# A ViT tower's second pass: convolution as tap-scaled projections on TensorE, and a gated expert mixture summed in PSUM

## Chip, cores and metric

One Trainium2 chip, one core. The metric is the device time of one execution in microseconds (us); lower is better. Values are compared as medians of several executions. "Half clock" and "full clock" below mean TensorE at 1.2 and at 2.4 GHz.

## What is computed

A tower of two layers over 32 images of 38 tokens, 192 features (D). Layer 0 has a state-space scan and a top-2 of 8 mixture of feed-forward experts; layer 1, which the change touches, has this:

```python
h = x @ down_W + down_b                      # 192 -> 96
for p in "fb":                               # forward and backward direction
    xs, z = split(h @ in_W, 2)               # 96 -> 2 * 192
    xc = silu(conv1d(xs, conv_w, 4 taps, per channel) + conv_b)
    dt, B, C = split(xc @ xproj_W, ...)      # 24, 16, 16
    dt = softplus(dt @ dt_W + dt_b)
    state = exp(-dt * A) * state + dt * xc * B    # over the tokens, 192 x 16 states
    y = (state . C + D * xc) * silu(z);  y = layernorm(y @ out_W)
x = x + (y_f + y_b) @ up_W + up_b
gate = top-2 of softmax(layernorm(x) @ router)    # 8 experts
x = x + sum_e gate[e] * (layernorm(x) @ expert_w[e] + expert_b[e])
```

## The kernel before

The images are cut into 4 groups (g) of 8 images, T = 304 tokens each. Features lie on the partitions: 128 "main" ones in a tile of 304 columns, and the remaining 64 packed as two halves of the tokens in 152 further columns (PK = 456). All of it is fp32.

The program has three stages: the first pass (layer 0's scan, 0 to 395 us), the sorted expert blocks (to 579 us), and the **second pass** (579 us to the end), the only one that the change alters in more than a few set-up instructions. `second_pass` (L404) lays out the second pass on each engine by hand as a sequence of parts:

- `part_b(None, None, 0)`, then for each group g `part_a(g, tail)` and `part_b(g, tail, nxt)`, and at the end `part_a(None, 3)` and `part_b(None, 3, None)`. I call them prologue, A0, B0, A1, B1, A2, B2, A3, B3, A-end, B-end.
- A part has 12 steps n (QSTEPS). In each, DVE multiplies B into a slot (`b_product`, L1117) and runs one scan over 2 x 304 columns (L1131), POOL multiplies by C (`product_step`, L652), PE sums over the states (`sum_step`, L1624), ACT takes the exponentials for two steps ahead (L778), and SP reads broadcast rows of 304 KB for dA and for BB from HBM into 4 slots (L542). Part A is the forward direction of group g, part B the backward one.
- Between the steps, at fixed steps that `HOOKS` maps to hooks c = 0 to 7, stands all other work: in part A the end of the previous group (`tail`: gated output, output norm, residual, router, gates) and the start of g's backward direction; in part B the expert mixture of `tail`, the output of g's forward direction, and the start of the next group (`nxt`: combine, layernorm, down-projection, convolution, step sizes). Each engine runs its queue in order, so a hook that waits holds all later steps on that engine.

The start of a direction is a chain: HB (L940, ACT), `project_half` x and z (L1581, PE), copy XS and Silu of z (`in_copies`, L737), `convolve` (L1174, DVE: 2 tensor_scalar and 6 scalar_tensor_tensor), Silu (`inputs`, L742), `project_states` and `project_steps` (L1602, L1608), raw steps (L756), `size_of_steps` (L1197), softplus (L765), `steps` (L1202). The memset at L1215 ends it; SP then writes the rows to HBM (`write_rows`) and reads them back before the next part can scan.

The mixture (`second_mixture`, L1383 on DVE and L1816 on PE) works with tokens on the partitions: 12 units of a group, each a product of 102 tokens with two experts' weights (384 columns, main and rest), and two instructions on DVE (L1388) that add gate times product from PSUM into q_ACC. `biases` and `start_sum` come before it, `back` (6 transposes) and `add_mixture` (L1393) after it. In `part_a` PE waits for `final`, which add_mixture of the group before gives, ahead of z's half of `project_half(1, ..)` and of the last `sum_step` of `tail`; DVE's `gated_output(tail, 1)` (L1222) waits for that sum.

## Time and profile before

| | us |
|---|---|
| median of 3 runs | 1198.69 (1198.34 to 1205.08) |
| the profiled execution, whole | 1201.87 |
| its span in the profile, first to last instruction | 1200.2 |
| second pass in it (from 579) | 621.2 |
| mean granted TensorE clock | 0.759 of full |

The profiled execution lies 3.2 us above the median, and 1.7 us of it lie outside its span. The numbers of the trace are of this execution alone. A row of the timeline gives start, duration, engine, line, output and inputs, count, and in brackets the engine's idle time before it and what ended that.

### The profile page before, as it was taken

Reading aid. Unit: us, or ns where it says so; the run is one execution under the profiler, and the core shown is the slowest. Engines: PE = TensorE matmul, PEld = TensorE weight load, DVE = VectorE, ACT = ScalarE, POOL = GpSimd, SP = SyncE. Lnnn points to the kernel's source line nnn. Section 1 sums busy time; section 2 is a strip of 40 time slices with the busy share of each in tenths; the row PEclk is TensorE's granted clock in tenths of the full one; section 3 lists DMA queues with packets and bytes.
Section 4 is the critical chain, followed back from the end, with each engine's and each line's share of the span. In section 5 each row is a group of like instructions: output and inputs, shape, how many; then the busy total and the mean of one; then the engine's idle time right before and its main releaser. Section 6 shows DMA issues by size and latency. Waiting matters only on the chain.

```text
span 1200.2 us, 11266 instructions
## 1 busy us (share of the span) xinstructions
PE 808.2 (67%) x3554; PEld 558.2 (47%) x3554; DVE 756.1 (63%) x1144; ACT 466.0 (39%) x857; POOL 416.5 (35%) x276
## 2 busy tenths in 40 slices
PE   4877867768653399998462667566866586757657
PEld 2533535435232389888331344444554454435423
DVE  3099898897993111111114884789877997699724
ACT  1345354354311032222034535472626464653130
POOL 0039455556664200000201643363235433225300
PEclk9777888877555599999756666676967698778857
DMA  9400000000000466777105664555454553546300
GB/s 342 184 30 1 32 7 8 17 1 24 2 1 25 134 199 225 231 218 226 54 9 128 157 158 113 141 140 141 125 129 120 149 125 85 147 120 163 75 0 8
DMA packets 52933, 125.71 MB, mean 105 GB/s; under 512 B 9215, under 2 KB 19782, under 8 KB 52630
## 3 DMA queue, kind: packets, MB, share of 16 engines
q1 hardware_dynamic: 48246, 118.57, 34.8%
q0 software_dynamic: 4496, 6.55, 2.2%
q8 instruction: 22, 0.36, 0.1%
q14 instruction: 25, 0.20, 0.1%
q10 hardware_dynamic: 144, 0.02, 0.0%
HBM read 106.98 MB, written 18.10 MB: 104 GB/s over the span
## 4 chain that ended last, share of the span: by engine, by line
DVE 36%; PE 32%; ACT 8%; DMA 8%; issue 8%; POOL 5%; SPq 2%; DVEq 0%; POOLq 0%; ACTq 0%
PE PS L1499 32%; DVE ST L1131 6%; DVE ST L1100 6%; DMA WXB<-ex_b 5%; DVE BB L1097 3%; DVE BB L1093 2%; DVE BB L1117 2%; DMA BB<-rows_d 2%; ACT L698 1%; POOL PR L652 1%; DVE q_ACC L1388 1%; POOL slots_d L615 1%; DMA CR<-c 1%; DVE PR L1109 1%; POOL q_TM L586 1%
## 5 line engine op out<-in xcount | busy, mean ns | idle before, releaser
L1499 PE MATMUL PS<-PR,CM 128*128 128x152 f32 (+1 forms) x512 | 159.9, 467 | 101.0 <-POOL PR L652 99.9
L1499 PEld LDWEIGHTS PS<-PR,CM 128*128 128x128 f32 x512 | 115.2, 264 | 139.2 <-POOL PR L652 114.1
L1131 DVE TENSOR_TENSOR_SCAN ST<-dA,BB 128x608 f32<-128x608 f32 x96 | 154.5, 1616 | 4.6 <-POOL PR L652 4.6
L652 POOL TENSOR_TENSOR PR<-ST,q_V 128x608 f32<-128x608 f32 x48 | 81.9, 1713 | 181.5 <-DVE ST L1131 165.8
L778 ACT ACTIVATE dA<-dA,negA 128x304 f32<-128x304 f32 x192 | 93.3, 539 | 124.3 <-DMA BB<-rows_d 124.0
L652 POOL TENSOR_TENSOR PR<-ST,p_V 128x608 f32<-128x608 f32 x48 | 84.2, 1758 | 151.9 <-DVE ST L1131 122.5
L1499 PE MATMUL PS<-p_S,SEL 128*64 128x152 bf16 (+1 forms) x576 | 82.9, 318 | 73.8 <-DVE PR L1109 38.3
L593 POOL TENSOR_TENSOR aP<-dA,p_DL 128x912 f32<-128x912 f32 x32 | 75.3, 2355 | 140.1 <-DVE q_UP L1158 75.6
L877 ACT ACTIVATE HID<-PS,WX 128x128 f32<-128x128 f32 x162 | 47.6, 365 | 137.6 <-PE PS L1499 137.6
L1499 PEld LDWEIGHTS PS<-p_S,SEL 128*64 128x64 bf16 (+1 forms) x576 | 30.2, 120 | 132.8 <-issue 48.7
L1100 DVE TENSOR_TENSOR_SCAN ST<-aP,BB 128x912 f32<-128x912 f32 x32 | 88.3, 2759 | 1.1
L1499 PE MATMUL PS<-XT,WX 128*128 128x128 f32 x324 | 66.4, 287 | 16.4 <-DMA WXB<-ex_b 13.2
L1329 DVE COPY XT<-PS 128x128 f32<-128x128 f32 x27 | 7.9, 292 | 107.7 <-PE PS L1499 107.7
L628 POOL DMA_DIRECT2D outs_d<-xp x27 | 14.6, 542 | 164.1 <-DVE xp L1337 164.1
L1499 PE MATMUL PS<-XT,WXR 128*128 128x128 f32 x324 | 64.0, 280 | 0.0
L795 ACT ACTIVATE dA<-PS,neg_dt 128x608 f32<-128x608 f32 x64 | 37.4, 635 | 64.8 <-PE PS L1499 64.7
L1499 PEld LDWEIGHTS PS<-XT,WX 128*128 128x128 f32 x324 | 50.6, 196 | 23.0 <-issue 22.1
L1499 PE MATMUL PS<-WX,HID 128*128 128x192 f32 x324 | 57.1, 326 | 0.0
L1117 DVE TENSOR_TENSOR BB<-BB,q_R 128x608 f32<-128x608 f32 x48 | 40.9, 852 | 23.4 <-DMA BB<-rows_d 23.0
L1499 PEld LDWEIGHTS PS<-WX,HID 128*128 128x128 f32 x324 | 53.5, 190 | 0.0
L1388 DVE SCALAR_TENSOR_TENSOR q_ACC<-PS,q_gate,q_ACC 102x192 f32<-102x192 f32 x96 | 39.6, 412 | 18.7 <-PE PS L1499 16.6
L1097 DVE TENSOR_TENSOR BB<-BB,dA 128x912 f32<-128x912 f32 x32 | 50.6, 1580 | 1.1
(349 smaller groups left out, 1739.1 us busy)
## 6 DMA issues: line engine op xcount, KB each, us to landing
dA<-rows_d SPq DMA_DIRECT2D x96, 304.0 KB, 3.8
BB<-rows_d SPq DMA_DIRECT2D x96, 304.0 KB, 4.5
WX<-ex_m SPq DMA_DIRECT2D x27, 963.0 KB
slots_d<-WXR SPq DMA_DIRECT2D x8, 960.0 KB, 26.3
WXR<-ex_r SPq DMA_DIRECT2D x27, 192.0 KB
xp<-x_p SPq DMA_DIRECT2D x4, 864.0 KB, 4.6
CM<-c SPq DMA_DIRECT2D x1, 2742.0 KB, 17.7
xp<-slots_d SPq DMA_DIRECT2D x27, 96.0 KB, 3.2
```

The source lines that it names most:

```text
L593: nc.gpsimd.tensor_tensor(aP[:, c % 2], dA[:, c % 2], P.DL[:, :].unsqueeze(1).broadcast_to([128, NC, PK]), ALU.mult).then_inc(ap_ready.sem, 1)
L652: nc.gpsimd.tensor_tensor(PRq[:, c % 2], STq[:, c % 2], DIRS[k].Cw.unsqueeze(1).broadcast_to([128, QB, T]), ALU.mult).then_inc(q_product.s ...
L778: last = nc.scalar.activation(dAq[:, slot, i, :], dAq[:, slot, i, :], ACT.Exp, scale=negA[:, j:j + 1])
L795: last = nc.scalar.activation(dA[:, c % 2, :, cols], PS[:, A_BANK:A_BANK + NC, cols], ACT.Exp, scale=neg_dt0[:, h:h + 1])
L877: last = nc.scalar.activation(HX[:, p, f, :], PS[:, WIDE_BANK + 2 * p + h, j * 128:(j + 1) * 128], ACT.Gelu, bias=WX[:, p, FFN + FT * D + ...
L1093: nc.vector.tensor_tensor(BB[:, c % 2], P.WV[:, :].unsqueeze(1).broadcast_to([128, NC, PK]), PS[:, B_BANK:B_BANK + NC, 0:PK], ALU.mult).th ...
L1097: nc.vector.tensor_tensor(BB[:, c % 2], BB[:, c % 2], dA[:, c % 2], ALU.mult).then_inc(b_times_a.sem, 1)
L1100: nc.vector.tensor_tensor_scan(flat(ST, False), flat(aP[:, c % 2], False), flat(BB[:, c % 2], False), 0.0, ALU.mult, ALU.add).then_inc(P.s ...
L1117: nc.vector.tensor_tensor(BBq[:, slot], BBq[:, slot], DIRS[k].Bw.unsqueeze(1).broadcast_to([128, QB, T]), ALU.mult).then_inc(b_times_w.sem, 1)
L1131: nc.vector.tensor_tensor_scan(flat(STq[:, c % 2], back), flat(dAq[:, slot], back), flat(BBq[:, slot], back), 0.0, ALU.mult, ALU.add).then ...
L1388: nc.vector.scalar_tensor_tensor(Q.ACC[0:TW, t, :], PS[0:TW, (4, 7)[u % 2], (e % 2) * D:(e % 2 + 1) * D], Q.gate[0:TW, 5, t, e:e + 1], Q.A ...
L1499: return nc.tensor.matmul(out, lhsT, rhs, start=first, stop=last)
```

## The change

Two parts of the second pass are computed in another way, and the hooks around them move.

**Convolution.** HB gets rows of 41 columns per image with 3 zero columns between images. The input weights are multiplied once by each of the 4 taps (two DVE instructions of 96 x 1280, ahead of the expert blocks); the x half is then the sum in PSUM of 4 projections from HB shifted by 0 to 3 columns: 12 products in place of 3. The bias goes into the Silu, which reads PSUM; XS, its copy and `convolve` are gone.

**Mixture.** The gates' rows (8 x 304) are written to HBM and read back as a broadcast into GX, 8 tiles of 128 partitions and 4 tiles with two experts' 64 rest rows. POOL multiplies them by the normalised tokens in 6 instructions of 128 x 608, and PE sums everything in two PSUM banks: 2 products for the biases and 24 with the expert weights, each 304 columns. `second_mixture`, `start_sum`, `biases` and `back` of this layer are gone.

**Order.** In part A, step sizes go from hook 4 to 3 and `steps` from 6 to 5, states and steps projections from hook 2 to 1; PE now projects z and the taps (15 products) after the wait for `final` and before the last `sum_step` of `tail`. In part B step sizes go from hook 6 to 5, the projections from c = 4 and 5 to 4.

```diff
@@ SP
+            def write_gates(g):
+                sp.wait_ge(Q.gates_T_ready.sem, Q.gates_T_ready.after(g, 1))
+                sp.dma_start(gates_d[:, :], Q.LW).then_inc(gates_out.sem, 16)
+            def read_gates(g):
+                sp.wait_ge(gates_out.sem, gates_out.after(g, 16))
+                sp.dma_start(GX[:, 0:EXPERTS, :].rearrange("p e t -> p (e t)"),
+                             gates_d.rearrange("e t -> (e t)").unsqueeze(0).broadcast_to([128, EXPERTS * T])).then_inc(gates_in.sem, 16)
+                for h in range(2):
+                    every = gates_d.rearrange("(e h) t -> h e t", h=2)[h:h + 1, :, :]
+                    sp.dma_start(GX[h * DR:(h + 1) * DR, EXPERTS:, :], every.broadcast_to([DR, EXPERTS // 2, T])).then_inc(gates_in.sem, 16)
...
                 for c in range(QSTEPS):
                     read_rows(g, 1, c)
+                    if g and c == SLOTS:
+                        write_gates(g - 1)
+                    if g and c == SLOTS + 1:
+                        read_gates(g - 1)
@@ POOL
+            def gate_inputs(g, part):
+                pool.wait_ge(gates_in.sem, gates_in.after(g, 48))
+                pool.wait_ge(x_doubled.sem, x_doubled.after(g, 1))
+                x = Q.Xm if 2 * part < EXPERTS else Q.XrK
+                nc.gpsimd.tensor_tensor(GX[:, 2 * part:2 * part + 2, :], GX[:, 2 * part:2 * part + 2, :],
+                                        x[:, :].unsqueeze(1).broadcast_to([128, 2, T]), ALU.mult).then_inc(x_gated.sem, 1)
             def part_b(g, tail, nxt):
...
+                for c in range(QSTEPS):
+                    if g is not None:
                         product_step(g, 1, c)
+                    if tail is not None and 0 <= c - MIX_FROM < MIX_PARTS:     # from step 4, 6 parts
+                        gate_inputs(tail, c - MIX_FROM)
@@ ACT
-            def in_copies(g, k):
...
             def inputs(g, k):
-                act.wait_ge(conv_ready.sem, conv_ready.after(g, k + 1))
...
+                act.wait_ge(in_mm.sem, in_mm.after(g, 2 * k + 1))
+                nc.scalar.activation(s.ZS, PS[:, Z_BANK[k], 0:PK], ACT.Silu)
+                act.wait_ge(in_mm.sem, in_mm.after(g, 2 * k + 2))
+                for h, cols in enumerate(MAIN_REST):
+                    nc.scalar.activation(s.UP[:, cols], PS[:, X_BANK, cols], ACT.Silu, bias=cm(d + "cb", h, h + 1))
...
@@ DVE part_a
-                        if c == 4:
+                        if c == 3:
                             size_of_steps(g, 1)
-                        if c == 6:
-                            steps(g, 1)
-                        if c == 1:
+                        if c == 5:
...
-                            convolve(g, 1)
+                            steps(g, 1)
@@ DVE part_b
-                    if tail is not None and c is not None and c >= 2:
-                        second_mixture(tail, 2 * c - 4)
-                    if tail is not None and c == 0:
-                        start_sum(Q, tail, 5, 4)
...
-                        if c == 4:
+                        if c == 5:
+                            size_of_steps(nxt, 0)
+                        if c == 7:
...
-                            convolve(nxt, 0)
-                        if c == 6:
-                            size_of_steps(nxt, 0)
-                        if c == 7:
                             steps(nxt, 0)
@@ PE
+            def project_taps(k):
+                out = PS[:, X_BANK, :]
+                def tap(s):
+                    return cm("fb"[k] + "taps", s * PAD, (s + 1) * PAD, p=BN), hb((-s, s)[k])
+                for s in range(4):
+                    w, x = tap(s)
+                    mm(seqs(out[:, 0:T]), w[:, 0:128], x, s == 0, s == 3)
+                for s in range(4):
+                    w, x = tap(s)
+                    mm(seqs(out[:, T:PK]), w[:, 192:320], x[:, 0:IMG // 2, :], s == 0, False)
+                    last = mm(seqs(out[:, T:PK]), w[:, 128:256], x[:, IMG // 2:, :], False, s == 3)
+                return last
...
+            def mixture(g, beside, part):
+                def into(name, col, x, first, last):
+                    mm(PS[:, 7, 0:T], cm(name, col, col + 128), x, first, last)
+                    return mm(PS[:, 4, 0:T], cm(name, col + 128, col + 256), x, first, last)
...
+                pe.wait_ge(x_gated.sem, x_gated.after(g, part + 1))
+                for i in (2 * part, 2 * part + 1):
+                    name, at = ("ew", i) if i < EXPERTS else ("ewp", i - EXPERTS)
+                    last = into(name, at * D, GX[:, i, :], False, part == MIX_PARTS - 1 and i % 2 == 1)
...
             def part_a(g, tail):
-                if g is not None:
-                    pe.wait_ge(bc_copied.sem, bc_copied.after(g, 2))
-                    project_half(1, 0)
                 if tail is not None:
                     pe.wait_ge(final.sem, final.after(tail, 0))
                 if g is not None:
-                    project_half(1, 1).then_inc(in_mm.sem, 1)
+                    project_z(1).then_inc(in_mm.sem, 1)
+                    pe.wait_ge(bc_copied.sem, bc_copied.after(g, 2))
+                    project_taps(1).then_inc(in_mm.sem, 1)
                 if tail is not None:
                     sum_step(tail, 1, QSTEPS - 1)
```

On PE, `mixture(tail, g, n - 5)` stands at the steps n = 5 to 10 of part B, at n = 5 between `project_states(nxt, 0)` and `project_steps(nxt, 0)`.

## Rows read from the trace of the kernel before

**Rows 1.** The page, part 1: busy time of each engine

```profile
PE 808.2 (67%) x3554; PEld 558.2 (47%) x3554; DVE 756.1 (63%) x1144; ACT 466.0 (39%) x857; POOL 416.5 (35%) x276
```

**Rows 2.** Windows of A0, B0, B1, B3: PE, PEld, DVE, ACT, POOL busy; clock, DMA share, GB/s

```profile
649.00:698.70 49.70, 25.82 (x66) 16.56 (x66) 42.06 (x46) 24.60 (x43) 27.68 (x17) 0.60 0.70 170
698.70:763.90 65.20, 42.35 (x120) 28.50 (x120) 45.37 (x60) 33.91 (x57) 24.02 (x13) 0.66 0.49 117
...
823.60:885.50 61.90, 47.29 (x173) 30.40 (x174) 55.07 (x86) 32.96 (x55) 19.34 (x12) 0.89 0.44 114
...
1083.50:1130.00 46.50, 35.30 (x129) 21.99 (x129) 43.33 (x60) 15.57 (x30) 21.96 (x13) 0.94 0.56 135
```

**Rows 3.** Timeline of DVE: the next group's start in B0 and B1

```profile
731.20 0.70 DVE L1180 TENSOR_SCALAR q_WV<-aP,CM 128x304 f32<-128x304 f32 x2 [3.88 <-ACT aP L739]
...
748.55 0.64 DVE L1200 SCALAR_TENSOR_TENSOR q_TM<-q_DL 128x456 f32<-128x456 f32 x1 [9.01 <-ACT q_DL L762]
...
756.68 0.07 DVE L1215 MEMSET q_DL<- 128x12 f32 x1
...
766.09 0.79 DVE L1117 TENSOR_TENSOR BB<-BB,q_R 128x608 f32<-128x608 f32 x1 [2.72 <-DMA BB<-rows_d]
...
879.40 0.07 DVE L1215 MEMSET q_DL<- 128x12 f32 x1
```

**Rows 4.** Timeline of PE: one product, then projections from HB (prologue, B0, A1, A2)

```profile
864.15 0.67 PE L1499 MATMUL PS<-q_UP,CM 128*128 128x304 f32 x2
...
613.13 4.42 PE L1499 MATMUL PS<-HB,CM 96*128 96x304 f32 x12 [0.60 <-ACT HB L940]
...
726.26 4.25 PE L1499 MATMUL PS<-HB,CM 96*128 96x304 f32 x12 [0.60 <-ACT HB L940]
...
766.87 2.66 PE L1499 MATMUL PS<-HB,CM 96*128 96x304 f32 x12
...
894.39 2.39 PE L1499 MATMUL PS<-HB,CM 96*128 96x304 f32 x6 [0.61 <-DVE Or L1397]
```

**Rows 5.** By line: duration in ns (min/median/max) of recurring instructions

```profile
L1388 DVE SCALAR_TENSOR_TENSOR q_ACC<-PS,q_gate,q_ACC x96: 386/418/420, 839.7 to 1195.3; 102x192 f32<-102x192 f32 x96
...
L1131 DVE TENSOR_TENSOR_SCAN ST<-dA,BB x96: 1391/1418/3106, 652.8 to 1128.9; 128x608 f32<-128x608 f32 x96
...
L1117 DVE TENSOR_TENSOR BB<-BB,p_R x48: 760/792/2064, 698.7 to 1125.6; 128x608 f32<-128x608 f32 x48
...
L652 POOL TENSOR_TENSOR PR<-ST,p_V x48: 1462/1475/3575, 704.1 to 1131.5; 128x608 f32<-128x608 f32 x48
```

**Rows 6.** Timelines of POOL and of DVE across the border of A1 and B1

```profile
822.51 4.48 POOL L652 TENSOR_TENSOR PR<-ST,q_V 128x608 f32<-128x608 f32 x2 [1.36 <-DVE ST L1131]
...
823.67 3.97 DVE L1117 TENSOR_TENSOR BB<-BB,p_R 128x608 f32<-128x608 f32 x2
```

**Rows 7.** Timeline of DVE: its first instruction after the block table

```profile
411.34 0.29 DVE L1329 COPY XT<-PS 128x128 f32<-128x128 f32 x1 [11.70 <-PE PS L1499]
```

**Rows 8.** Timeline of DVE in A2: gated output and residual of `tail`

```profile
898.92 0.81 DVE L1222 SCALAR_TENSOR_TENSOR p_TM<-p_UP,CM,PS 128x304 f32<-128x304 f32 x2 [4.58 <-PE PS L1499]
...
919.70 0.53 DVE L1435 SCALAR_TENSOR_TENSOR q_Hm<-PS,CM,HID 128x304 f32<-128x304 f32 x1 [3.68 <-PE PS L1499]
```

**Rows 9.** Waits for rows in A0, from DVE's timeline; a DMA issue, KB, us to landing

```profile
649.00 0.79 DVE L1117 TENSOR_TENSOR BB<-BB,q_R 128x608 f32<-128x608 f32 x1 [9.84 <-DMA BB<-rows_d]
652.05 0.79 DVE L1117 TENSOR_TENSOR BB<-BB,q_R 128x608 f32<-128x608 f32 x1 [2.27 <-DMA BB<-rows_d]
...
rows_d<-q_DL SPq DMA_DIRECT2D x1, 152.0 KB, 1.8
```

**Rows 10.** Timeline of DVE: add_mixture after B3, gates' rows, last instruction

```profile
1135.04 0.47 DVE L1396 TENSOR_TENSOR Om<-q_Hm,PS 128x304 f32<-128x304 f32 x1 [4.76 <-PE PS L1578]
...
1173.60 0.46 DVE L1078 COPY q_LW<-PS 8x304 f32<-8x304 f32 x1 [0.86 <-PE PS L1563]
...
1196.97 0.45 DVE L1397 TENSOR_TENSOR Or<-q_Hr,PS 64x304 f32<-64x304 f32 x1
```

More of the change, by code:

```diff
@@ L29 @@
 SLOTS, AHEAD = 4, 2
+MIX_PARTS, MIX_FROM = 6, 4
 HOOKS = {0: 0, 1: 1, 2: 2, 3: 3, 5: 4, 6: 5, 7: 6, 8: 7}
@@ L901, in part_a @@
                             logits(Q, tail, 5, cm("er_b", p=EXPERTS))
+                            nc.scalar.activation(Q.XrK[DR:128, :], Q.Xr, ACT.Copy).then_inc(x_doubled.sem, 1)
                         if c == 7:
@@ L1172, in first_scan_output @@
                 dve.wait_ge(scan_out.sem, scan_out.after(g, 1))
-            def convolve(g, k):
-                d, CV = "fb"[k], DIRS[k].CV
-                links[PREP] = 8 * k
-                dve.wait_ge(in_copied.sem, in_copied.after(g, k + 1))
-                for h, cols in enumerate(MAIN_REST):
-                    last = nc.vector.tensor_scalar(CV[:, cols], XS[:, cols], cm(d + "cw", 4 * h + 3, 4 * h + 4),
-                                                   cm(d + "cb", h, h + 1), ALU.mult, ALU.add)
-                link(PREP, g, last)
-                for s in range(1, 4):
-                    for h, cols in enumerate(MAIN_REST):
-                        src, dst = seqs(XS[:, cols]), seqs(CV[:, cols])
-                        if d == "b":
-                            src, dst = src[:, :, s:SEQ], dst[:, :, 0:SEQ - s]
-                        else:
-                            src, dst = src[:, :, 0:SEQ - s], dst[:, :, s:SEQ]
-                        last = nc.vector.scalar_tensor_tensor(dst, src, cm(d + "cw", 4 * h + 3 - s, 4 * h + 4 - s), dst,
-                                                              ALU.mult, ALU.add)
-                    if s < 3:
-                        link(PREP, g, last)
-                    else:
-                        last.then_inc(conv_ready.sem, 1)
             def size_of_steps(g, k):
@@ L1204, in steps @@
                 s = DIRS[k]
+                links[PREP] = 5 * k
                 dve.wait_ge(exp_dt.sem, exp_dt.after(g, k + 1))
@@ L1344, in copies @@
                     copy_y(*previous(i, p))
+            dve.wait_ge(s_const[2], 32)
+            for d in "fb":
+                taps = cm(d + "taps", p=BN).rearrange("p (s n) -> p s n", n=PAD)
+                last = nc.vector.tensor_tensor(taps, taps, cm(d + "in_x", p=BN).unsqueeze(1).broadcast_to([BN, 4, PAD]), ALU.mult)
+            last.then_inc(taps_ready, 1)
             copy_x(0, 0)
@@ L1484, in part_b @@
                             output_norm(g, 0)
-                    if tail is not None and c is not None and c >= 2:
-                        second_mixture(tail, 2 * c - 3)
                 if is_last(tail):
@@ L1564, in gates_T @@
                 last.then_inc(s.gates_T.sem, 1)
-            def biases(s, g, bank01, bank2, bias):
-                pe.wait_ge(s.gates_T_ready.sem, s.gates_T_ready.after(g, 1))
-                for t, a in enumerate(STARTS):
-                    out = PS[0:TW, bank01, t * D:(t + 1) * D] if t < 2 else PS[0:TW, bank2, 0:D]
-                    last = mm(out, s.LWK[:, a:a + TW], bias, True, True)
-                last.then_inc(s.bias_mm.sem, 1)
             def back(s, g, bank_m, bank_r):
@@ L1848, in part_a @@
                             logits(Q, tail, 5, cm("er_w", 0, 128), cr("er_w", 0, 128))
-                    if g is not None and c == 2:
+                    if g is not None and c == 1:
                         project_states(g, 1)
@@ L1864, in part_a @@
                             logits_T(Q, tail, 4)
-                    if g is not None and c == 2:
+                    if g is not None and c == 1:
                         project_steps(g, 1)
@@ L1874, in part_b @@
                     c = HOOKS.get(n)
-                    if tail is not None and c == 0:
-                        biases(Q, tail, 5, 4, cm("eb"))
                     if g is not None:
@@ L1879, in part_b @@
                             direction_out(g, 0)
-                    if nxt is not None and c == 5:
-                        project_steps(nxt, 0)
-                    if tail is not None and c is not None and 2 <= c < STEPS - 1:
-                        second_mixture(tail, g, 2 * c - 2)
+                    if nxt is not None and c == 4:
+                        project_states(nxt, 0)
                     if g is not None and n:
@@ L1890, in part_b @@
                             if tail is not None:
-                                pe.wait_ge(Q.acc_started.sem, Q.acc_started.after(tail, 1))
+                                pe.wait_ge(Q.gates_T_ready.sem, Q.gates_T_ready.after(tail, 1))
                             pe.wait_ge(mixed.sem, mixed.after(nxt, TILES))
@@ L2039, in _arrays @@
         put(d + "in_z", with_blanks(I[p + "in_W"][:, D:2 * D]))
-        put(d + "cw", _main_rest(I[p + "conv_w"]))
+        cw = np.asarray(I[p + "conv_w"]).reshape(D, 4)
+        taps = np.concatenate([with_blanks(cw[None, :, 3 - s]) for s in range(4)], axis=1)
+        put(d + "taps", np.broadcast_to(taps, (BN, 4 * PAD)))
         put(d + "cb", _main_rest(I[p + "conv_b"]))
```

131 lines of the change are left out of this document (56 added, 75 removed).

## The prediction

> **What bounds the kernel now.** I read the page first: no engine is busy for more than 67% of the span [rows 1], so no engine's total is the limit, and the question is which wait ends last in each stretch. The windows per part come next [rows 2]. B1 lasts 61.9 us with DVE busy for 55.1 us, and B3 46.5 us with 43.3 us: there DVE's queue looks like the bound. But B0, which has no mixture at all and only 45.4 us of DVE work, lasts 65.2 us, longer than B1. The difference is the granted TensorE clock: 0.66 in B0 and 0.89 in B1. A part B with a following group is therefore held by two things of nearly one length: DVE's queue, and the chain that starts the next group (layernorm, projections, convolution, step sizes), most of whose links are waits for PE and ACT. The mixture's products fill PE and keep its clock up. So what the change takes from DVE in B1 and B2 is not a gain by itself.
>
> The timeline of DVE gives that chain in B0 [rows 3]: convolution at 731.2, step sizes at 748.55 after 9.0 us of idle waiting, the memset that ends it at 756.7, and the next part's first multiply at 766.1, 9.4 us later, by way of HBM. In B1 the memset stands at 879.4, 55.8 us after the part's start at 823.6; in B0 it is 58.0 us after 698.7.
>
> **Prices.** A product of 304 columns takes two instructions and 0.51 us from start to start at full clock (0.67 us with its fill) (the row at 864.15) [rows 4], 1.02 us at half. x and z together (6 products, 1216 columns) took 4.25 us at half clock in B0, 2.66 us in A1, mostly at full [rows 4]. POOL's multiply of 128 x 608 takes 1.47 us; DVE's multiply and scan of a step 0.78 and 1.42 us, about 2.05 us together as they overlap a little [rows 5]. An L1388 takes 0.42 us.
>
> POOL and DVE also get in each other's way. While POOL runs two multiplies (822.5 to 827.0), DVE's two multiplies of 0.79 us take 3.97 us together [rows 6], and the longest scan takes 3.1 us instead of 1.42 [rows 5]. L1388, which reads one operand from PSUM, never takes more than 0.42 us [rows 5]. So the work that goes from DVE was work that ran beside POOL for nothing, and the 24 new multiplies on POOL (6 a group) are of the kind that blocks scans.
>
> **Part by part** (change of the time of each):
>
> *Set-up.* Two DVE multiplies of 96 x 1280 ahead of the blocks: at the rate of L1117 (0.78 us per 608) 1.6 us each. They follow the block table, where DVE waits 11.7 us for the first block [rows 7]. 0; without that cover, +3.3. The constants grow by some 1.3 MB, loaded in the first 15 us and first needed far later. 0.
>
> *Prologue.* PE ran x and z at half clock in 4.42 us [rows 4]. Now: z 2.1 us, then 12 products (2432 columns) for the taps. All at half they take 8.1 us. In B0's row the clock rose 4 us after the start (six products in 4.25 us, and what followed ran at full), so I take 4.4 us at half and the last 1730 columns in 2.9: 7.3 us from HB, plus 1.4 us of Silu. Before it was 4.4 + 0.55 (XS) + 3.2 (convolve) + 1.3. With PE warmer for what follows I take -2.5 (bounds -5 to +1).
>
> *A0.* `convolve` goes: 3.2 us plus a stretched instruction, 4.2 us of DVE's queue. Step sizes one hook earlier will wait for PE and ACT, but the later wait for POOL's gathers absorbs that. -4.5 (-6 to 0).
>
> *B0.* Chain: HB 726.2, taps done 733.6 by the same sum, Silu done 735.0 where it was 738.6 by ACT's timeline; four exponentials, two projections and copies give raw steps at 742 instead of 748.5. Two scan steps (instead of one) stand between size and `steps`, at 2.1 and 3.3 us, then 4.3 us: memset at 752.4 instead of 756.7. -4.3 (-7 to 0).
>
> *A1, A2, A3.* Here the change also loses. PE must do z and taps between `final` and the last sum of `tail`, for which DVE stands still in `gated_output`, already 4.6 us in A2 [rows 8]. In A2 and A3 the two steps after `final` (z, 608 columns, and the sum) took 4.4 us at half clock. Now come 3040 columns and the sum: all half 12.2 us; with the clock rising after about 5 us, 8.7 us. So the gated output comes 4.3 us later (up to 7.8). In A1 `final` is no wait and PE is at full clock: 9 more products, 1824 columns, 3.1 us.
> After it, the chain to the residual gets shorter. Before, the states' projections ran at half clock ahead of the up-projection, and DVE waited 3.7 us for it [rows 8]; the residual came 19.9 us after the gate. Now the states are ready with the first hook. Counted link by link (Silu 3.3, copy 0.4, mean, states, sum and variance on PE, Ln and Exp with two table loads to 10.3; norm, sum and find_rows; up-projection to 15.4, residual to 16.4): -3.5, in A1 -2.6. `convolve` itself saves little there, since the norm after it waits for ACT anyway. From the residual to the end, `steps` fills the wait for the layernorm's rstd: -2.4. A1 -1.9, A2 and A3 -1.6 each (bounds of A2: -6, everything at full clock, to +3, everything at half).
>
> *B1, B2.* DVE loses 24 x 0.42 = 10.1 us of mixture, 0.9 of start_sum and 4.3 of convolve. But the chain holds: up to HB it looks like B0 (27.5 us after the start, against 26.8 in B1); I give 1 us for a warmer PE. Then u is ready some 8.7 us after HB, and mixture part 0 (4 products, 2.0 us) stands on PE between states and steps: raw steps come about 1 us to 2 us earlier than before. From there two scan steps, `steps`, and on POOL the products of steps 7 and 8 and two to three gate multiplies compete: 8.3 us plus 1.3 (lock of one multiply) to 5.6 (of four), before 10.3. -0.5 each (-8 to +6).
>
> *The gates' rows.* The broadcast is 1.25 + 0.62 = 1.87 MB. Reading rows brings 608 KB in 3.05 us when issued without a gap (DVE starts at 649.0 and 652.05 on successive landings [rows 9]), 200 GB/s; later ones 2.5 us, 245 GB/s. That is 7.6 to 9.3 us, plus some 2.6 of latency, between the rows of steps 5 and 6, which are needed only when DVE waits for the chain anyway. 0 in B1 and B2; in B3, where nothing else holds DVE, the rows of step 6 come at about 1108.
> The rows say 200 to 245 GB/s. The Trainium skill, page "DMA: Bandwidth & Descriptors", section Bandwidth, gives 341 GB/s for a transfer of 1 MB over 128 partitions. By that estimate the read takes 5.5 us and the end comes some 2 us earlier; no row here shows such a broadcast in one transfer.
>
> *B3 and A-end.* No chain of a next group. Until 1105.5 (gates landed) the part runs 1 to 2 us ahead of before. Then DVE has 7 steps of 2.0 us, POOL 7 products and 6 gate multiplies, each 1.35 effective once they only take turns: 14 + 17.5 = 31.5 us, to 1137; the last product ended before at 1133. +4.5. `add_mixture` no longer waits behind `back` (it started at 1135.0 [rows 10]), PE is free at the last product: -2.2. Together +2.3 (-6 to +9).
>
> *B-end.* Gates' rows are ready at 1174.06 [rows 10]. Then: write 2.1 us (a write lands in 1.8 [rows 9]), read 9.7, first gate multiply 1.5: 1187.3. PE has 24 products; it has been idle, so 5 us at half clock (5 of them), 19 x 0.51 = 9.7: 14.8 us, to 1202.1, with 0.9 for the last additions 1203.0 instead of 1197.4 [rows 10]. Nothing covers this. +5.5 (+3 to +9).
>
> Sum: -2.5 - 4.5 - 4.3 - 1.9 - 0.5 - 1.6 - 0.5 - 1.6 + 2.3 + 5.5 = -9.6 us. The profiled execution would go from 1201.9 to 1192.3; it lies 3.2 us over the median, so against 1198.7 I forecast **1189**, within 1%, which is about what a measurement of this kernel can tell from no change.
>
> **Rivals.**
>
> *DVE was the bound of B1 to B3 after all* (0.25). For it: 55.1 of 61.9 us busy. If PE stays warm (taps and mixture together give it more work than before) and POOL's multiplies fall into DVE's idle time, B1 and B2 lose 7.5 us each and B3 with A-end 6: -9.6 - 14 - 8.3 = -32, 1167. Against it: B0's 65 us with 45 us of DVE work.
>
> *PE cold in the A parts* (0.11): taps at half clock delay each gated output by 7.8 in A2 and A3, 6 in A1, and the prologue and B0 gain nothing: about +10 on the forecast, 1199, no difference.
>
> *POOL's gate multiplies block the scans* (0.14), the slower side. One mechanism: 24 multiplies of 1.47 us that no idle time of DVE hides. If in B1 and B2 all six lie on the path and the mixture no longer covers the products, each costs 7 more than I took, B3 4 more: -9.6 + 18 = +8.4; with A2's start as in the case above, some +14, 1212. It decides from about 10 us of added blocking, that is when half of the 18 multiplies in B1 to B3 (26 us) stands in DVE's way beyond what I counted. For it: [rows 6]; against it: DVE stands idle for 7 to 20 us in such parts.
>
> That the change does not do what it says (tap products run slower from rows with pitch 41) would show as longer products; no row has such an operand, and I give it no case of its own.
>
> **How the numbers follow.** Forecast 0.50, of which 0.17 fall below 1186.7 (1% faster) as its own bounds are about 8 us; rivals 0.25, 0.11 and 0.14, the last with 0.12 beyond 1210.7 or at its edge. Faster 0.42, same 0.46, slower 0.12. The range must reach half into the first rival and to the edge of the last: 1168 to 1208; the forecast's own is 1181 to 1197.
>
> **What would show it.** B0 some 4 us and A0 some 4 us shorter; B1 and B2 still near 62 us, with DVE busy only some 42 and a clock under 0.8; DVE's wait before gated output in A2 at 9 us; scans stretched beyond 2.5 us behind gate multiplies from step 5 of B; B3 at or over 46 us; from the gates' rows to the end 29 us instead of 23.8. Wrong it would be if B1 shrinks by more than 5 us, or if A2 grows.

## The result, and the profile after

The changed kernel took 1217.70 us (median of 4 runs, 1213.05 to 1225.80), beside 1201.88 for the kernel before on the same chip: ratio 1.0139, 95% interval 1.0100 to 1.0178. The forecast was 1189, within 1%; the result lies outside its range and on the other side. The profiled execution took 1218.23 us, span 1216.5.

The page, part 1, of the changed kernel (to be read against [rows 1]):

```profile
PE 826.4 (68%) x3666; PEld 584.5 (48%) x3666; DVE 711.5 (58%) x978; ACT 447.5 (37%) x847; POOL 471.1 (39%) x300
```

DVE lost 44.6 us of work, POOL gained 54.6 (its 24 new multiplies are 35 of them at 1.47 us each [rows 5], the rest is longer instructions), and the span grew by 16.3: what left DVE came back as idle time. To see where, I cut both traces at the same events of DVE: a part A runs from the first gated-output instruction of direction 1 to the copy of the gates' rows, a part B from there to the next gated output. The windows of before, from A1 to B2 (columns: window, length, busy us of PE, PEld, DVE, ACT, POOL with counts; clock, DMA share, GB/s):

```profile
770.60:828.89 58.29, 35.47 (x112) 25.01 (x113) 51.93 (x83) 34.46 (x59) 30.88 (x18) 0.68 0.59 150
828.89:898.92 70.03, 54.70 (x197) 36.00 (x196) 55.48 (x90) 33.95 (x57) 21.35 (x13) 0.84 0.50 127
898.92:959.90 60.98, 36.40 (x112) 25.38 (x113) 52.05 (x82) 33.57 (x57) 27.42 (x17) 0.70 0.52 132
959.90:1028.44 68.54, 53.09 (x197) 34.97 (x196) 55.47 (x90) 33.95 (x57) 21.33 (x13) 0.88 0.49 122
```

The same four, then B-end, of the changed kernel:

```profile
761.33:821.03 59.70, 35.63 (x113) 24.84 (x114) 48.72 (x74) 29.83 (x55) 29.95 (x17) 0.77 0.52 136
821.03:896.94 75.91, 59.67 (x224) 42.53 (x222) 46.96 (x56) 32.41 (x56) 32.89 (x19) 0.84 0.56 142
896.94:957.41 60.47, 38.46 (x112) 26.80 (x113) 48.72 (x75) 29.83 (x55) 29.91 (x17) 0.72 0.51 133
957.41:1035.39 77.98, 61.51 (x225) 43.85 (x223) 47.65 (x55) 32.40 (x56) 34.12 (x19) 0.82 0.52 134
...
1185.41:1213.32 27.91, 17.50 (x52) 11.76 (x52) 0.85 (x2) 0.00 (x0) 8.59 (x6) 0.69 0.25 68
```

The B windows, cut so, hold the wait for the gated output: they grew by 5.9 and 9.4 us while DVE's work in them fell by 8. The timeline of the changed kernel shows that wait at the start of A3, on PE and on DVE (columns: start, duration, engine, instruction, count, idle before and its releaser):

```profile
1025.47 8.78 PE L1491 MATMUL PS<-HB,CM 96*128 96x304 f32 x30 [2.76 <-DVE Or L1399]
1034.08 1.20 PE L1491 MATMUL PS<-PR,CM 128*128 128x152 f32 x8
...
1035.39 0.81 DVE L1228 SCALAR_TENSOR_TENSOR p_TM<-p_UP,CM,PS 128x304 f32<-128x304 f32 x2 [9.98 <-PE PS L1491]
```

The 30 instructions (z and the taps, 3040 columns) take 8.78 us, where at full clock 304 columns take 0.51 [rows 4], 5.1 in all: by that some 70% of them ran at half clock, and PE had been idle for 2.76 us before them. Only then comes the last sum. In A2 the same wait is 8.30 us, where it was 4.58 before [rows 8].

Behind the residual comes the stretch to the copy of the gates' rows. In A1 it was, before and then in the changed kernel (columns as above):

```profile
791.41:828.89 37.48, 23.38 (x83) 17.50 (x82) 36.42 (x54) 18.25 (x34) 22.24 (x13) 0.69 0.65 161
...
779.46:821.03 41.57, 23.48 (x74) 16.68 (x73) 37.11 (x52) 16.98 (x31) 24.98 (x14) 0.71 0.59 158
```

DVE has this in it now:

```profile
792.77 2.07 DVE L1212 TENSOR_SCALAR p_TM<-p_OM 128x456 f32<-128x456 f32 x1 [2.05 <-ACT p_OM L804]
...
797.56 0.46 DVE L1024 TENSOR_TENSOR q_Xm<-q_Cm,q_RS 128x304 f32<-128x304 f32 x1
...
803.79 0.18 DVE L1053 COPY q_gate<-PS 102x24 f32<-102x24 f32 x1 [1.34 <-PE PS L1491]
```

`steps` (L1212) waits for ACT ahead of `scale` (L1024), whose rstd (the reciprocal standard deviation of the layernorm) was ready at 792.2. My first theory was that the loss of the A parts has two causes, the place of the taps on PE and this order on DVE.

### The profile page after: what moved, and what is told of

Same layout as the page of the kernel before. It is cut to its first block, busy times and chain, and to the rows that moved or that the text cites. A ratio compares the mean times of both kernels' runs of the same rounds, so it can differ in the third digit from the quotient of the medians.

```text
span 1216.5 us, 11333 instructions
## 1 busy us (share of the span) xinstructions
PE 826.4 (68%) x3666; PEld 584.5 (48%) x3666; DVE 711.5 (58%) x978; ACT 447.5 (37%) x847; POOL 471.1 (39%) x300
## 4 chain that ended last, share of the span: by engine, by line
PE 36%; DVE 28%; ACT 10%; issue 9%; DMA 8%; POOL 6%; SPq 2%; DVEq 0%; POOLq 0%; ACTq 0%
PE PS L1491 36%; DVE ST L1128 6%; DMA WXB<-ex_b 4%; DVE ST L1159 3%; DVE BB L1125 3%; POOL PR L679 2%; DVE BB L1121 2%; ACT L735 2%; DMA BB<-rows_d 2%; POOL slots_d L642 1%; DVE BB L1145 1%; POOL xp L665 1%; ACT dA L813 1%; DMA CR<-c 1%; DVE PR L1137 1%
## 5 line engine op out<-in xcount | busy, mean ns | idle before, releaser
L1491 PE MATMUL PS<-PR,CM 128*128 128x152 f32 (+1 forms) x512 | 156.8, 459 | 64.8 <-POOL PR L679 64.5
L1159 DVE TENSOR_TENSOR_SCAN ST<-dA,BB 128x608 f32<-128x608 f32 x96 | 172.2, 1800 | 25.1 <-issue 13.7
L1491 PEld LDWEIGHTS PS<-PR,CM 128*128 128x128 f32 x512 | 111.6, 254 | 100.9 <-POOL PR L679 76.8
L679 POOL TENSOR_TENSOR PR<-ST,q_V 128x608 f32<-128x608 f32 x48 | 86.7, 1814 | 186.1 <-DVE ST L1159 152.9
L813 ACT ACTIVATE dA<-dA,negA 128x304 f32<-128x304 f32 x192 | 93.1, 538 | 146.1 <-DMA BB<-rows_d 145.9
L1491 PE MATMUL PS<-XT,WX 128*128 128x128 f32 x324 | 66.1, 286 | 14.8 <-DMA WXB<-ex_b 11.7
L1491 PE MATMUL PS<-WX,CM 128*128 128x304 f32 x192 | 60.2, 466 | 19.4 <-POOL WX L699 19.3
L1491 PE MATMUL PS<-HB,CM 96*128 96x152 f32 (+1 forms) x240 | 59.4, 418 | 7.6 <-DVE Or L1399 5.2
L1145 DVE TENSOR_TENSOR BB<-BB,q_R 128x608 f32<-128x608 f32 x48 | 45.6, 950 | 22.9 <-DMA BB<-rows_d 22.6
L1491 PEld LDWEIGHTS PS<-HB,CM 96*128 96x128 f32 x240 | 47.6, 240 | 21.3 <-issue 7.8
L1491 PEld LDWEIGHTS PS<-WX,CM 128*128 128x128 f32 x192 | 39.2, 210 | 37.7 <-POOL WX L699 24.4
```

What stands on the lines that cost most here:

```text
L679: nc.gpsimd.tensor_tensor(PRq[:, c % 2], STq[:, c % 2], DIRS[k].Cw.unsqueeze(1).broadcast_to([128, QB, T]), ALU.mult).then_inc(q_product.s ...
L813: last = nc.scalar.activation(dAq[:, slot, i, :], dAq[:, slot, i, :], ACT.Exp, scale=negA[:, j:j + 1])
L1145: nc.vector.tensor_tensor(BBq[:, slot], BBq[:, slot], DIRS[k].Bw.unsqueeze(1).broadcast_to([128, QB, T]), ALU.mult).then_inc(b_times_w.sem, 1)
L1159: nc.vector.tensor_tensor_scan(flat(STq[:, c % 2], back), flat(dAq[:, slot], back), flat(BBq[:, slot], back), 0.0, ALU.mult, ALU.add).then ...
L1491: return nc.tensor.matmul(out, lhsT, rhs, start=first, stop=last)
```

## The experiments

Ratios are against the kernel before, timed beside each on the same chip (medians 1199.9 to 1200.7). Times of parts come from one profiled execution of each kernel. Where an expectation counts "products" of PE by 24, 18 or 12, it means single instructions, of which a product has two.

**Each half alone.** `mix_only` is the kernel before with the gated mixture; `taps_only` the changed kernel with the old one.

> The mixture's half of the change alone, on the old convolution (same output). My theory (the time is lost in the second pass's A parts, by the tap products that PE runs ahead of the last sum and by the steps that DVE takes ahead of the scale): about 1194 us, 3 to 10 us under before, because the 24 scalar_tensor_tensor of a group leave DVE's B parts and the A parts keep the order of before. Rival M (the mixture costs it: POOL's gate products and the write and read of the gates hold up the scans): 1208 to 1215 us, slower than before.

> The convolution's half alone, with the new order of size_of_steps, steps, softplus and the projections, on the old mixture (same output; the mixture's accumulator lies in the buffer of the first pass's weights). My theory: 1210 to 1218 us; A1, A2 and A3 each some 3 to 9 us longer than in before, as in the changed kernel (+4.9, +3.2, +10.3). Rival M: 1195 to 1203 us, A parts within 1 us of before.

Measured: mix_only 1202.62 us, ratio 1.0018 (0.9984 to 1.0052): no difference, neither my 1194 nor rival M's 1208. taps_only 1210.22, ratio 1.0092 (1.0057 to 1.0126), as expected: counted from the memset or `Or` ahead of the gated output, A1, A2 and A3 are 6.5, 7.4 and 5.3 us longer than before (its windows from A1 to B2, cut as above, are 60.5, 74.6, 63.2, 74.2 us). Most of the loss comes with the convolution's half, and the mixture's half gains nothing, although DVE's work in B1 fell from 55.5 to 50.8 us.

**The order on DVE.** `steps_last`, from the changed kernel:

```diff
-                        if c == 5:
-                            if tail is not None:
-                                dve.wait_ge(out_mm.sem, out_mm.after(tail, 2))
-                            steps(g, 1)
...
                         if c == 5:
                             scale(Q, tail, 0)
+                    if g is not None and c == 5:
+                        if tail is not None:
+                            dve.wait_ge(out_mm.sem, out_mm.after(tail, 2))
+                        steps(g, 1)
```

> The changed kernel with DVE's steps of direction 1 behind the scale of the tail's normalization instead of ahead of it. Theory: the stretch from residual to scale shrinks from 18.5, 18.5 and 17.6 us to 11 to 13 in A1, A2 and A3; the kernel gains 3 to 5 us a part, about 1206 us in all (range 1202 to 1212). Rival C (the A parts are bound by the scans' inputs and PE's clock, order within a hook does not matter): within 3 us of the changed kernel.

Measured 1216.11, ratio 1.0158 (1.0121 to 1.0196), the changed kernel's time. The time is rival C's. `scale` came after 13 us in A1, as expected, but from the residual to the gates' rows it stayed 41.3 us (41.6 changed, 37.5 before). DVE's waits in that stretch moved and shrank: in the changed kernel

```profile
DVE p_TM L1212 <- ACT p_OM L804: 2.1, 1, 2.1
DVE q_gate L1053 <- PE PS L1491: 1.3, 1, 1.3
```

and in steps_last (columns: total us, times, longest)

```profile
DVE q_Xm L1024 <- ACT q_RS L735: 1.5, 1, 1.5
```

but DVE's busy time went up from 37.1 to 38.7, with longer instructions (L1025 takes 2.30 us instead of 0.46), so the stretch kept its length. Half of my first theory fell.

**The order on PE.** `sum_first`, from the changed kernel:

```diff
 def part_a(g, tail):
                 if tail is not None:
+                    sum_step(tail, 1, QSTEPS - 1)
                     pe.wait_ge(final.sem, final.after(tail, 0))
                 if g is not None:
                     project_z(1)...
                     project_taps(1)...
-                if tail is not None:
-                    sum_step(tail, 1, QSTEPS - 1)
```

> The changed kernel with PE's last sum of direction 1 ahead of the wait for the previous group's final, of the z projection and of the 24 tap products. Theory: the wait of gated_output falls from 8.30 to under 4 us in A2 and from 9.98 to under 3 us in A3 (8.78 us of half-clock products stood between Or and the last sum), 8 to 12 us gained in all: about 1208 us. Rival C: the tap products then delay the convolution's output and with it the chain of direction 1 by as much, within 3 us of the changed kernel.

Measured 1201.32, ratio 1.0014 (0.9992 to 1.0036): 16 us gained, more than the 8 to 12 expected. The start of A3 in this run, PE and DVE:

```profile
1015.66 2.49 PE L1491 MATMUL PS<-PR,CM 128*128 128x152 f32 x16
1020.07 5.41 PE L1491 MATMUL PS<-HB,CM 96*128 96x304 f32 x30 [1.91 <-DVE Or L1399]
...
1020.05 0.82 DVE L1228 SCALAR_TENSOR_TENSOR p_TM<-p_UP,CM,PS 128x304 f32<-128x304 f32 x2
```

The sum is done before `Or`, the gated output has no wait, and the block runs at nearly full clock (5.41 us against 5.1).

**Is that loss the place of the products alone, and did before have it too?** Two kernels from the kernel before: `before_more_products` repeats the x projection behind `final` (the output stays the same), `before_sum_first` moves the sum.

```diff
before_more_products:
-                    project_half(1, 0)
                 if tail is not None:
                     pe.wait_ge(final.sem, final.after(tail, 0))
                 if g is not None:
+                    for _ in range(4):
+                        project_half(1, 0)
                     project_half(1, 1).then_inc(in_mm.sem, 1)
```

> The kernel before, with the x projection of direction 1 repeated four times behind the wait for final (18 more products, all 30 ahead of the last sum, as many as z and taps in the changed kernel; the output is the same and nothing else changes). If the place of 30 products ahead of the last sum is by itself what the changed kernel loses in its A parts: the wait of gated_output grows to 8 to 9 us in A2 and 8 to 10 in A3, A1 by 2 to 4, and the kernel is 10 to 16 us slower, 1211 to 1217. If the changed kernel's loss needs its other edits (hooks, POOL's products, the gates' reads): under 5 us slower.

> The kernel before with PE's last sum of direction 1 ahead of the x and z projections and of the wait for final, as in sum_first. If the order was already a cost in before: 0.3 us of half-clock time a product, 6 z products of 1.3 us and the wait for Or leave the sum's path, so the wait of gated_output (4.58 in A2, 2.49 in A3) falls by 1 to 2.5 us each and the kernel by 2 to 5 us, about 1197. If the place of the sum costs only with the taps behind it: within 1.5 us of before.

before_more_products: 1213.12 us, ratio 1.0107 (1.0058 to 1.0156), 13 us more, inside what was expected, and so are its waits of the gated output: 2.7 us in A1, 8.4 in A2, 9.7 in A3. Its A3 (PE, then DVE) is the changed kernel's:

```profile
1030.33 8.41 PE L1499 MATMUL PS<-HB,CM 96*128 96x304 f32 x30 [2.87 <-DVE Or L1397]
...
1039.88 0.81 DVE L1222 SCALAR_TENSOR_TENSOR p_TM<-p_UP,CM,PS 128x304 f32<-128x304 f32 x2 [9.70 <-PE PS L1499]
```

before_sum_first: 1188.14, ratio 0.9901 (0.9867 to 0.9935), 12 us less, where I had expected 2 to 5. The order was a cost in the kernel before already. At the start of A3 the gated output has no wait:

```profile
1011.54 2.28 PE L1499 MATMUL PS<-PR,CM 128*128 128x152 f32 x8
1013.61 2.46 PE L1499 MATMUL PS<-HB,CM 96*128 96x304 f32 x12
...
1014.53 0.81 DVE L1222 SCALAR_TENSOR_TENSOR p_TM<-p_UP,CM,PS 128x304 f32<-128x304 f32 x2
```

So sum_first's 16 us are not all a loss that the change brought. With the order mended on both sides the change still costs some 13 us (1201.3 against 1188.1, ratios 1.0014 against 0.9901). The next runs look for those.

**The tap block in the B parts.** In B1 of sum_first (PE, ACT, DVE, DVE):

```profile
845.18 7.10 PE L1491 MATMUL PS<-HB,CM 96*128 96x304 f32 x30 [0.60 <-ACT HB L974]
...
852.32 0.79 ACT L781 ACTIVATE q_UP<-PS,CM 128x304 f32<-128x304 f32 x2 [3.11 <-PE PS L1491]
...
856.16 1.48 DVE L1159 TENSOR_TENSOR_SCAN ST<-dA,BB 128x608 f32<-128x608 f32 x1 [5.38 <-issue]
...
863.14 0.63 DVE L1205 SCALAR_TENSOR_TENSOR q_TM<-q_DL 128x456 f32<-128x456 f32 x1 [5.51 <-ACT q_DL L797]
```

ACT waits in order for the taps, its next decays (the exponentials, L813) start at 855.1, and the scan that needs them starts at 856.2 after 5.4 us of idle time; the profile names no releaser for it ("issue"), the times fit the decays. Then abs (the first step of `size_of_steps`), one hook early, waits 5.5 us more. `half_taps` leaves two of the four taps out (`range(4)` to `range(2)`: half of the convolution is not computed); `old_hooks` puts the chain of the direction back at before's hooks in both parts; `b_hooks` does so in the B parts alone:

```diff
 DVE part_b
-                        if c == 5:
+                        if c == 6:
                             size_of_steps(nxt, 0)
 ACT part_b
-                            inputs(nxt, 0)
+                            inputs_z(nxt, 0)
                         if c == 4:
+                            inputs_x(nxt, 0)
                             projected(nxt, 0)
 PE part_b
-                    if nxt is not None and c == 4:
-                        project_states(nxt, 0)
+                    if nxt is not None and c == 5:
+                        project_steps(nxt, 0)
...
                     if nxt is not None and c == 4:
-                        project_steps(nxt, 0)
+                        project_states(nxt, 0)
```

> sum_first with two of the four taps left out (12 tap products instead of 24 a direction; half of the convolution is not computed). Theory T (PE's block of z and taps, 7.1 us in B1, stalls POOL's products through the two PR buffers and ACT's decays through the in-order wait, and both stall the scans): 2 to 3.5 us off each of B0, B1, B2 and 0 to 1.5 off each A part, about 1192 us. Rival S: under 1 us a part, 1198 to 1201.

> sum_first with the direction's chain back at the hooks of before, on all three engines: ACT takes z's Silu at the old place and the x Silus one hook later, projections, raw steps, abs and softplus stand where before has them (part A c = 2, 3, 4, 5, steps at 6; part B abs at c = 6). Theory H (in sum_first DVE reaches abs before ACT's raw steps, 5.51 us idle in B1, and ACT waits in order for the tap products ahead of its decays): DVE's idle before abs in B1 falls below 1.5 us, 2 to 4 us gained in each of B1 and B2 and 1 to 3 in each A part, about 1191 us (range 1185 to 1197). Rival S (the waits only change their place, because the scans' inputs limit a part): within 3 us of sum_first's 1201.

> sum_first with the chain of before's hooks in the B parts alone (z's Silu at c = 3, x's Silus and projections at c = 4, steps' projection at c = 5, abs at c = 6); the A parts keep the changed kernel's hooks. From the profiles before: B0, B1, B2 as in old_hooks (58.6, 65.2, 65.7), A1, A2, A3 as in sum_first (61.3, 61.2, 60.0): about 1189 us (range 1185 to 1194). If the A parts come out at old_hooks' 65 and 62 all the same, the hooks of A are not what lengthened them, and it stays at 1194.

half_taps: 1185.90, ratio 0.9884 (0.9835 to 0.9934), 15 us under sum_first for 12 instructions (6 products) a direction less, and 6 us under theory T's 1192; B0, B1, B2 are 2.4, 3.4 and 4.1 us shorter, A1 to A3 2.8, 2.4 and 0.8. Rival S is out, and the A parts pay as well. Twelve instructions are 2.1 us at full clock; in B1 and B2 the block also ran at full clock (3.35 us, where sum_first's took 7.10 and 8.00). Theory T's way, through POOL and ACT, is not shown by it: the scan's wait in B1 fell only from 5.4 to 4.4 us.

old_hooks: 1194.38, ratio 0.9952 (0.9922 to 0.9981), 7 us gained. The number is in theory H's range, but its sign is not there: abs in B1 and B2 still waits 4.8 and 5.6 us (under 1.5 was expected). What went is the scan's wait for decays, 5.4 to 0.2 us in B1 and 6.5 to 0.5 in B2 (with a new wait of 1.5 us for POOL there), as ACT now takes the decays ahead of the taps' Silus. B1:

```profile
849.10 1.43 DVE L1164 TENSOR_TENSOR_SCAN ST<-dA,BB 128x608 f32<-128x608 f32 x1 [0.17 <-DVE BB L1150]
...
859.86 0.63 DVE L1210 SCALAR_TENSOR_TENSOR q_TM<-q_DL 128x456 f32<-128x456 f32 x1 [4.81 <-ACT q_DL L799]
```

The windows of B1 and A2:

```profile
821.24:886.40 65.16, 49.80 (x195) 35.20 (x194) 49.91 (x56) 32.76 (x56) 34.33 (x19) 0.87 0.59 153
886.40:951.44 65.04, 40.74 (x142) 29.89 (x143) 47.65 (x74) 34.73 (x60) 28.02 (x18) 0.74 0.53 135
```

against sum_first's 67.5 and 61.2. The B parts gained (B0, B1, B2 3.9, 2.3, 2.4 us); A1 stayed and A2 and A3 lost 3.9 and 2.4, where 1 to 3 us of gain were expected; there DVE now waits 4.8 and 6.5 us for the up-projection ahead of the residual (sum_first: 0.2 and 0.6). b_hooks: 1194.26, ratio 0.9940 (0.9914 to 0.9967), with A parts of 58.5, 64.9 and 61.7: the A parts did not go back to sum_first's 61.2 and 60.0, though their hooks did. By what I had written the hooks of A are then not what lengthens them. The traces show what differs in A2: PE's 30 instructions start after 2.00 us of idle time and take 5.41 us in sum_first, after 2.53 and 7.10 in b_hooks, after 4.02 and 8.12 in old_hooks, and DVE waits 4.3, 5.9 and 6.5 us for the product behind them. In taps_best the block again took 5.41 us, after 1.07 of idle time, and A2 61.0. What sets those idle times from run to run stays open.

`split_taps` cuts the block of b_hooks in two (main columns at n = 3, the packed half at n = 4 behind the sum):

> b_hooks with the tap products of a B part cut in two: the 4 of the main columns behind z at n = 3, the 8 of the packed half at n = 4 behind the sum of step 3. Theory T (the unbroken block holds back the sums, and they POOL's products and the scans): 1 to 2 us off each of B0, B1, B2, 3 to 6 us in all, about 1185 us. Rival S (it is the length of the direction's chain, not the block, that costs): within 2 us of b_hooks.

Measured 1194.47, ratio 0.9963 (0.9941 to 0.9985): no gain, rival S. With b_hooks' order the block's length as such does not cost. That what half_taps gained is the work's and the clock's is then the likely reading, but no run separates the two.

**The mixture.** `mix_no_pool` is mix_only with POOL's gate products cut to 8 of 608 columns, so that most of the gating is left out:

> mix_only with POOL's gate products cut from 608 columns to 8 (the gating of the expert inputs is left out; writes, broadcast reads and PE's 26 products stay). Theory P (DVE's released 4.7 us of a B part are taken back by POOL's six products, which delay POOL's scan products and share the port with DVE): B1 and B2 each 3 to 6 us shorter than in mix_only (72.0 and 69.2), the end 7 to 8 shorter, about 1188 us in all. Rival D (DVE was not the bound of a B part, its released time turns into waits for DMA and PE whatever POOL does): B1 and B2 within 1.5 us of mix_only, only the end gains, about 1194 us.

Measured 1193.47, ratio 0.9950 (0.9923 to 0.9977). The windows B1, B2 and B3 (each to the next gated output) of mix_only, then of mix_no_pool:

```profile
827.60:899.64 72.04, 54.41 (x189) 37.95 (x188) 50.83 (x63) 33.83 (x57) 35.30 (x19) 0.81 0.59 149
...
960.58:1029.73 69.15, 52.08 (x189) 36.28 (x188) 53.78 (x64) 33.83 (x57) 34.91 (x19) 0.83 0.58 148
...
1089.63:1141.15 51.52, 36.58 (x128) 24.25 (x126) 38.87 (x33) 13.66 (x26) 35.89 (x18) 0.87 0.56 138
```

```profile
825.20:892.53 67.33, 51.66 (x189) 36.53 (x188) 45.62 (x64) 33.83 (x57) 26.42 (x19) 0.85 0.63 160
...
952.91:1021.62 68.71, 51.53 (x189) 35.67 (x188) 45.52 (x63) 33.83 (x57) 26.31 (x19) 0.85 0.59 153
...
1081.81:1125.63 43.82, 34.89 (x128) 24.57 (x126) 33.74 (x34) 13.66 (x26) 29.73 (x18) 0.84 0.59 161
```

Six POOL products lengthen DVE's instructions by 5.2 us in B1 and 8.3 in B2 (50.8 and 53.8 busy against 45.6 and 45.5, counts within one). In B2 that changed the window by 0.4 us, in B1 by 4.7, in B3, where no next group's chain runs, by 7.7. But B2's window ends with the wait for the gated output of A3, and that was 2.5 us in mix_only and 4.6 in mix_no_pool: up to `Or` B1, B2 and B3 are 4.7, 2.5 and 6.9 us shorter. Theory P holds in B1 and B3 and half in B2, where the next wait took back what was gained; rival D's "within 1.5 us" is met by B2's window alone. The whole gained 8 to 9 us.

**The end.** `old_hooks_end` gives the last group's six products to DVE:

> old_hooks with the last group's six gate products on DVE, which has nothing else to do there, instead of POOL (POOL takes 1.43 us each, 8.6 in a row; a DVE product of this size takes 0.78). All theories: the stretch from q_LW to the last Or falls from 27 us to 22 to 24, so 3 to 5 us under old_hooks; under 1 us gained would say that the read of the gates, not the products, sets it.

Measured 1197.03, ratio 0.9980 (0.9954 to 1.0007), not the 3 to 5 us under old_hooks that I expected; the stretch from q_LW to the last `Or` took 27.2 us instead of 28.2. Its timeline, DVE and PE:

```profile
1175.71 2.90 DVE L1489 TENSOR_TENSOR WX<-WX,q_Xm 128x608 f32<-128x608 f32 x4 [11.51 <-DMA WX<-gates_d]
1176.56 13.97 PE L1502 MATMUL PS<-WX,CM 128*128 128x304 f32 x48 [9.90 <-DVE WX L1489]
```

DVE is done by 1180.0, and PE needs 14.0 us for its 48 instructions, part of them at half clock. In mix_no_pool, where POOL takes 1.0 us, the stretch is 27.1 all the same. The end is write, read and PE's products.

**The best of it.** `taps_best` is taps_only with the moved sum and b_hooks' B parts; `taps_best_split` adds the cut.

> taps_only (old mixture on DVE) with the moved sum and before's hooks in the B parts. Theory (the mixture's half of the change is worth nothing or less: in the B parts POOL's six products and the lock they share with DVE eat DVE's 4.7 us, and the end grows by 4 us): about 1183 us, 4 to 8 us under b_hooks, and the fastest so far. Rival (the mixture's half pays once the convolution's is in order): 1189 or more.

> taps_best with the cut of split_taps. By theory T 3 to 6 us under taps_best, about 1179 us; by S within 2 us of it.

Measured 1185.49, ratio 0.9881 (0.9848 to 0.9913), the fastest median of the kernels that compute everything; the split one 1187.36, ratio 0.9908 (0.9872 to 0.9943), no different. taps_best lies 9 us under b_hooks: on top of the mended convolution the old mixture is the better one. But before_sum_first, one statement moved in the kernel before, stands at 0.9901 (0.9867 to 0.9935): the two intervals overlap (and the two were not timed beside each other), so the convolution on TensorE, with all that was mended, shows no gain over DVE's.

## Why the prediction was wrong

Changes of each part in the two profiled executions, by the prediction's own cuts where its text gives them: prologue -4.1 (forecast -2.5), A0 -2.1 (-4.5), B0 -4.6 (-4.3), A1 +4.9 (-1.9), B1 +2.2 (-0.5), A2 +3.2 (-1.6), B2 +2.0 (-0.5), A3 +10.3 (-1.6), B3 with A-end +2.0 (+2.3), B-end +4.5 (+5.5); the start before them -1.9 (0). Here an A part begins with the memset or `Or` before the gated output. The three A parts are off by 23.5 us of the 25.9 in all.

- **The chain of the A parts, -2.6 and -3.5 up to the residual and -2.4 behind it, is the step that failed, and most of all its last term.** Up to the residual came -2.7, -2.3 and +1.2, 5.8 us off; behind it +4.1, +1.8 and +1.6, 14.7 off: 20.5 us in all. I had `steps` "fill the wait" for rstd, one hook earlier. The kernel before had little to fill: from the residual to the gates' rows DVE was busy for 36.4 of 37.5 us in A1, 37.0 of 39.8 in A2 and 36.7 of 39.0 in A3. In the changed kernel it was busy for 37.1 of 41.6 in A1: abs had gone from the stretch, but the rest was longer (beside POOL busy for 25.0 us instead of 22.2), and new waits for ACT and PE came in (2.1 and 1.3 us). steps_last puts `steps` behind `scale` and does not mend it. The hooks go with it: in the seven kernels whose A parts have before's hooks (old_hooks and old_hooks_end, with the taps on PE, are two) the stretch takes 37.9 to 40.2 us from residual to gates' rows, 39.5 in the mean; in the nine with the new hooks 39.9 to 42.0, 41.0 in the mean. So it was a loss of some 1.5 us a part, and up to 4 against this profile of before, where I had a gain of 2.4. In old_hooks the stretch up to the residual gave it back (25.0 us in A2, against 19.1 in sum_first), so in the whole the hooks of A showed no effect. A3's +1.2 up to the residual goes with the clock: the products behind its gated output ran at half clock in two places and in A2 in one (six instructions in 2.23 us against 1.19).
- **The wait before the gated output, +4.3 in A2 and A3, +3.1 in A1,** was the right mechanism and mis-sized in one place: +3.5, +3.7 and +7.5, 3.0 off in sum. A3 was the rival's "PE cold" (7.8). before_more_products shows the mechanism alone, 13 us. It is the largest loss of the change; I had it in the sum, and the gains that were to outweigh it did not come. What I had not seen is that the wait which I read in before (4.58 us, [rows 8]) came from the same order: before_sum_first takes it away, for 12 us in all.
- **Rival "DVE was the bound of B1 to B3"** is out for the changed kernel: with 8 us less work in B1 the part did not shrink. In mix_no_pool, without POOL's work, B3 shrank from the 49.7 us of before to 43.8.
- **Rival "POOL's gate multiplies block the scans"** is right as a mechanism (7.7 us in B3, 4.7 in B1) but not from 10 us on in the whole (8 to 9 us, mix_only against mix_no_pool), and half of it I had in the sum: mix_only came out at +2. That its number, 1212, is nearest to the result is chance; the cause was another.
- **B0** came out near the forecast (-4.6, of which 4.3 us lie behind its gated output), but that is not shown to be the chain: in mix_only and before_sum_first, which keep DVE's convolution, B0's memset also came 3.7 and 3.2 us earlier after its gated output. In the five profiles of kernels whose B0 is the one of before, that stretch took 48.5 to 52.1 us, and before's own was the longest; the changed kernel's took 47.8.
- **Prologue and A0** are off by -1.6 and +2.4, which nearly cancel. The taps' term itself was right: the block took 7.7 us in the prologue and 7.3 in B0 (7.3 forecast).
- **B1 and B2** (+2.2, +2.0) lie in their bounds. That the work which left DVE would be no gain was right. What I had not seen is ACT: it waits in order for the taps and holds the decays of the scans (6.7 us of DVE's idle time in B1 of the changed kernel). Putting the hooks back took that wait away and gave 2 to 4 us in each B part.
- **B-end**, +5.5 forecast, +4.5 measured, by the right terms: the read of 1.87 MB took 9.0 us from its issue at 1166.72 to 1175.71 in old_hooks_end (9.7 forecast), and PE's products 15.1 in the changed kernel (14.8). Over the whole 9.0 us that is 208 GB/s, but it holds the start and the landing: from 1168.72 to 1174.00 the DMA engines were busy for 99% and moved 289 GB/s. The Trainium skill gives 341 GB/s in "DMA: Bandwidth & Descriptors", section Bandwidth, for 1 MB over 128 partitions, and for the DMA engines' busy span alone; so it stands beside the 289 and not beside the 208. The sum needed the time from issue to the first multiply, and for that the rows of before were the better source.

Of what I named as proof against me, "if A2 grows" came true.

## What to carry to other kernels

Before a block of products goes into an in-order queue, look at what stands behind it and who waits for that: here a sum of 8 instructions stood behind 30, and moving it ahead was worth more than the whole rewrite, also in the kernel that was not rewritten. Taking work from an engine that is busy for 80% of a part gained nothing here, since a chain of other engines was as long; and a stretch in which it is busy for 97% has no wait that moved work could fill. Price moved work at its destination, with what it does to the instructions beside it and behind it in the queue. And compare several profiles before a change of 2 to 4 us in one part is given a cause: unchanged parts differed by that much here.

## What the runs showed of the hardware

- The same six POOL products of 128 x 608 cost DVE 5.2 us of longer instructions in B1 and 8.3 in B2 (mix_only against mix_no_pool), with instruction counts within one.
- The same 30 instructions on PE took 8.78 us in A3 of the changed kernel, after 2.76 us of idle time, 8.41 in before_more_products after 2.87, and 5.41 in sum_first after 1.91 us of idle time behind 16 instructions without a gap; 5.1 would be full clock.
- before_sum_first's profiled execution is 16.8 us shorter than before's (the medians differ by 12). The waits ahead of the gated output that the move removes explain 4.6 us (A2), 2.5 (A3) and 2.3 (A-end); A2 is 3.7 us shorter behind its gated output besides, B0 3.2, and the rest is spread over other parts. Smaller gaps ahead of PE's blocks may be behind a part of it; no run here tells.
- A broadcast of 1216 KB into 128 partitions landed 7.4 us after its issue (median of four in the changed kernel; 6.2 us for the last, when no other reads run).
